# Wavelet mix with projection: the synthesis cut into two half reaches on two row groups of TensorE

**Trace summary.** The page is one execution under the profiler, slowest core; times in us unless marked ns, Lnnn a source line. Parts: engine busy times, 40 slices in busy tenths (PEclk is TensorE's granted clock), DMA queues, the critical chain, the costliest instruction groups (busy, mean ns, idle before and its releaser), DMA issues.

```text
span 304.4 us, 4552 instructions; the slowest of 8 cores (303.2 to 304.4 us)
## 1 busy us (share of the span) xinstructions
PE 293.0 (96%) x1468; PEld 249.7 (82%) x1468; DVE 223.6 (73%) x317; ACT 121.8 (40%) x211; POOL 264.0 (87%) x214
## 2 busy tenths in 40 slices
PE   8699999999999999999999999999999999999990
PEld 3288888888888888888888888888888888888880
DVE  1367877778777787777877788777877778777770
ACT  2534443344434444344433444334443444433230
POOL 3599999999999999999999999999999999998460
PEclk9799999999999999999999999999999999999998
DMA  6999999999999899999898888999889856033127
GB/s 138 341 347 347 343 360 300 310 329 303 361 254 282 280 325 341 347 272 267 291 336 267 270 339 237 286 308 325 252 275 362 243 227 253 0 140 138 59 114 241
DMA packets 12884, 82.26 MB, mean 270 GB/s; under 512 B 1997, under 2 KB 2110, under 8 KB 3134
## 3 DMA queue, kind: packets, MB, share of 16 engines
q1 hardware_dynamic: 8010, 54.60, 56.9%
q10 hardware_dynamic: 4788, 27.35, 25.3%
q0 software_dynamic: 64, 0.03, 0.1%
HBM read 54.71 MB, written 27.26 MB: 269 GB/s over the span
## 4 chain that ended last, share of the span: by engine, by line
POOL 62%; issue 31%; DMA 3%; POOLq 1%; DVE 0%; ACT 0%; PE 0%
POOL x_lo L223 42%; POOL rec_lo L232 20%; DMA w_sb<-w_t 3%; POOLq L222 0%; POOLq L115 0%; DVE xt_sb L386 0%; POOL w_sb L216 0%; ACT x_hi L328 0%; PE proj_ps L287 0%; DVE warm_sb L357 0%; ACT w_hi L342 0%; POOLq L231 0%; DVE w_sb L358 0%
## 5 line engine op out<-in xcount | busy, mean ns | idle before, releaser
L271 PEld LDWEIGHTS rec_ps<-synthesis_sb,coefs_sb 81*128 81x128 f32 x832 | 146.9, 189 | 9.7
L271 PE MATMUL rec_ps<-synthesis_sb,coefs_sb 81*128 81x218 f32 (+2 forms) x832 | 154.6, 328 | 0.0
L232 POOL TENSOR_TENSOR rec_lo<-rec_sb,rec_hi 128x512 fp32r<-128x512 f32 x104 | 132.3, 1272 | 24.9 <-ACT rec_hi L336 24.8
L223 POOL TENSOR_TENSOR x_lo<-x_sb,x_hi 128x512 fp32r<-128x512 f32 x104 | 134.2, 1292 | 6.9 <-ACT x_hi L328 6.9
L336 ACT ACTIVATE rec_hi<-rec_sb 128x512 fp32r<-128x512 f32 x104 | 65.7, 632 | 165.3 <-DVE rec_sb L378 165.3
L378 DVE SCALAR_TENSOR_TENSOR rec_sb<-xt_sb,fine_sb,rec_ps 128x512 f32<-128x512 f32 x104 | 77.7, 747 | 60.1 <-PE rec_ps L271 60.1
L386 DVE SCALAR_TENSOR_TENSOR xt_sb<-proj_ps,bias_sb,xt_sb 128x512 f32<-128x512 f32 x104 | 78.0, 750 | 2.5 <-PE proj_ps L287 1.2
L365 DVE TENSOR_TENSOR coefs_sb<-coefs_ps,scale_sb 81x512 f32<-81x512 f32 x104 | 71.4, 687 | 4.7 <-PE coefs_ps L260 4.7
L328 ACT ACTIVATE x_hi<-x_sb 128x512 fp32r<-128x512 f32 x104 | 63.4, 614 | 0.8 <-DMA x_sb<-x_in 0.8
L255 PE MATMUL coefs_ps<-x_hi,analysis_lo 128*81 128x512 f32 x104 | 54.0, 519 | 1.9 <-ACT x_hi L328 1.9
L260 PE MATMUL coefs_ps<-x_lo,analysis_hi 128*81 128x512 f32 x104 | 41.9, 403 | 0.8 <-POOL x_lo L223 0.8
(11 more groups left out here) (14 smaller groups left out, 7.7 us busy)
## 6 DMA issues: line engine op xcount, KB each, us to landing
xt_sb<-xt_in SPq DMA_DIRECT2D x26, 1024.0 KB, 8.9
x_sb<-x_in SPq DMA_DIRECT2D x25, 1024.0 KB, 9.0
out<-xt_sb ACTq DMA_DIRECT2D x25, 1024.0 KB, 6.5
x_sb<-x_in SPq DMA_DIRECT2D x4, 256.0 KB, 5.5
out<-xt_sb ACTq DMA_DIRECT2D x4, 256.0 KB, 5.7
synthesis_sb<-synthesis_m SPq DMA_DIRECT2D x1, 69.0 KB
analysis_sb<-analysis_m ACTq DMA_DIRECT2D x1, 40.5 KB, 4.4
w_sb<-w_t POOLq DMA_DIRECT2D x2, 16.0 KB, 7.2
```

The lines of the kernel that those rows point to most:

```text
L223: nc.gpsimd.tensor_tensor(x_lo[:, n % SPLIT_SETS, :], x_sb[:, g % X_SLOTS, w, :], x_hi[:, n % SPLIT_SETS, :].bitcast(fp32), ALU.subtract). ...
L232: nc.gpsimd.tensor_tensor(rec_lo[:, i, :], rec_sb[:, i, :], rec_hi[:, i, :].bitcast(fp32), ALU.subtract).then_inc(rec_lo_made, 1)
L271: mm = nc.tensor.matmul(rec_ps[:, n % REC_BANKS, begin:end], coefs_sb[:, g % COEF_SETS, w, p * PAIR:(p + 1) * PAIR], synthesis_sb[:, skip: ...
```

**Old kernel.**

| what | value |
|---|---|
| median of 3 runs | 306.43 us (305.81 to 306.93) |
| the profiled execution's own time | 306.19 us |
| its span, slowest core (4) | 304.4 us |
| spans of the eight cores | 303.2 to 304.4 us |
| granted TensorE clock, eight cores | 0.986 to 0.994 |
| TensorE matmul, busy | 293.0 us (96%) |
| GpSimd, busy | 264.0 us (87%) |
| VectorE, busy | 223.6 us (73%) |
| ScalarE, busy | 121.8 us (40%) |
| DMA | 82.26 MB, mean 270 GB/s; share in the two large queues 56.9% and 25.3% |

**Computes.**

```python
# x: (8, 512, 207, 64) = batch, time, node, channel
sig = x.transpose(0, 2, 3, 1).reshape(-1, T)      # one signal for each batch entry, node and channel
a, details = sig, []
for _ in range(3):
    a, d = _dwt(a)                 # 8 taps, stride 2: low and high band
    details.append(d)
coeffs = [a] + details[::-1]       # 4 components
enh = [c * w[i] for each component i, w by channel]
rec = enh[0]
for d in enh[1:]:
    rec = _idwt(rec[:, :d.shape[-1]], d)
xr = rec.reshape(B, N, D, T).transpose(0, 3, 1, 2)
return x + xr @ proj_w.T + proj_b
```

**Patch.** The 81 coefficients of a window are sorted by their place in time and cut into halves of 40 and 41, which lie on partitions 0 to 39 and 64 to 104 (105 rows with a gap of zeros). Each half has a reach of 130 times, cut to 88 and 82 at the two ends of the signal. TensorE's `synthesise` takes two pairs m, and for each the pair m - 2: for every window it issues the first half of m and then the second half of m - 2, which lie in different row groups and write different banks. The order on TensorE is now by batches of two: two such syntheses, two analyses, two projections; the projection lags the first half by four pairs. The other engines follow the same batches. rec_ps has four banks in place of three, coefs_ps two in place of three; xt_sb has seven slots in place of six, x_hi and x_lo six in place of five. GpSimd still makes all low parts, but for those of windows 1 and 3, which VectorE makes. The load of synthesis_sb moves to ScalarE's queue, the last group's stores to SyncE's, and ScalarE copies w_hi behind its first eight x_hi.

```diff
+HALVES = (40, 41)
+HALF_AT = (0, 64)
+ROWS = HALF_AT[1] + HALVES[1]
+HALF_REACH = ((-42, 88), (46, 176))
+REACH = 130
...
+BATCH = 2
+BATCHES = STEPS // BATCH
+HALF_LAG = BATCH
+PROJ_LAG = 2 * BATCH
+AHEAD = 3 * BATCH
+LEAD = AHEAD + BATCH
...
+XT_SLOTS = 7
+X_BEFORE_XT = 3
+SPLIT_SETS = 6
+COEF_BANKS = 2
 COEF_SETS = 3
-REC_BANKS = 3
+REC_BANKS = 4
...
+VECTOR_X_LOW = (1, 3)
+def analyses_of(b):
+    if b == 0:
+        return range(WINDOWS, AHEAD + BATCH)
+    return range(AHEAD + BATCH * b, min(AHEAD + BATCH * (b + 1), STEPS))
+def pairs_of(b, lag):
+    return range(max(BATCH * b - lag, 0), min(BATCH * (b + 1) - lag, STEPS))
+def windows_to_split(b):
+    return range(LEAD + BATCH * b, min(LEAD + BATCH * (b + 1), STEPS))
...
@@ gpsimd
             for n in range(LEAD):
-                split_low(n)
-            for n in range(STEPS):
-                if n + LEAD < STEPS:
-                    split_low(n + LEAD)
-                split_rec(n)
+                split_x(n)
+            for b in range(BATCHES + 1):
+                for n in windows_to_split(b):
+                    split_x(n)
+                for n in pairs_of(b, HALF_LAG):
+                    split_rec(n)
@@ tensor
-            def synthesise(n):
-                g, p = n // PAIRS, n % PAIRS
-                pe.wait_ge(scaled, (g + 1) * WINDOWS)
-                if n >= REC_BANKS:
-                    pe.wait_ge(mixed, n - REC_BANKS + 1)
-                for w in range(WINDOWS):
-                    begin, end = max(w * WINDOW - BEFORE, 0), min((w + 1) * WINDOW + BEHIND, TIME)
...
-                mm.then_inc(synthesised, 1)
+            def half(m, which, w):
+                g, p = m // PAIRS, m % PAIRS
+                rows = slice(HALF_AT[which], HALF_AT[which] + HALVES[which])
+                first = w * WINDOW + HALF_REACH[which][0]
+                begin, end = max(first, 0), min(first + REACH, TIME)
+                return nc.tensor.matmul(rec_ps[:, m % REC_BANKS, begin:end],
+                                        coefs_sb[rows, g % COEF_SETS, w, p * PAIR:(p + 1) * PAIR],
+                                        synthesis_sb[rows, begin - first:end - first],
+                                        start=which == 0 and w == 0, stop=which == 1 and w == WINDOWS - 1,
+                                        skip_group_check=True)
+            def synthesise(b):
+                for i in range(BATCH):
+                    m, before = BATCH * b + i, BATCH * b + i - HALF_LAG
+                    for w in range(WINDOWS):
+                        if m < STEPS:
+                            if w == 0:
+                                pe.wait_ge(scaled, (m // PAIRS + 1) * WINDOWS)
+                                if m >= REC_BANKS:
+                                    pe.wait_ge(mixed, m - REC_BANKS + 1)
+                            mm = half(m, 0, w)
+                            if w == WINDOWS - 1:
+                                mm.then_inc(half_synthesised, 1)
+                        if before >= 0:
+                            if w == 0:
+                                pe.wait_ge(half_synthesised, before + 1)
+                            mm = half(before, 1, w)
+                            if w == WINDOWS - 1:
+                                mm.then_inc(synthesised, 1)
...
-            for n in range(STEPS + PROJ_LAG):
-                if n < STEPS:
-                    synthesise(n)
-                if n + AHEAD < STEPS:
-                    analyse(n + AHEAD)
-                if n >= PROJ_LAG:
-                    project(n - PROJ_LAG)
+            for b in range(BATCHES + 2):
+                if b <= BATCHES:
+                    synthesise(b)
+                for n in analyses_of(b):
+                    analyse(n)
+                if b == 2:
+                    pe.wait_ge(w_hi_made, 1)
+                    pe.wait_ge(w_lo_made, 1)
+                for n in pairs_of(b, PROJ_LAG):
+                    project(n)
@@ vector
+            split_x(1)
+            split_x(3)
...
                 if n >= REC_SETS:
-                    dve.wait_ge(projected, n - REC_SETS + 1)
+                    dve.wait_ge(rec_lo_made, n - REC_SETS + 1)
...
+            for b in range(BATCHES + 2):
+                for n in pairs_of(b, HALF_LAG):
+                    mix(n)
+                for n in analyses_of(b):
+                    scale(n)
...
+                for n in pairs_of(b, PROJ_LAG):
+                    add_up(n)
```

More of the change, by code:

```diff
@@ L29 @@
 CORE_OF = [16, 16, 32]
-COEFS = sum(HALO_OF) + sum(CORE_OF)
-BEFORE, BEHIND = 42, 48
-REACH = BEFORE + WINDOW + BEHIND
+HALVES = (40, 41)
[3 more added lines that the diff above has]
+REACH = 130
 PAIR = 2 * CHANNELS
@@ L42, with x_lows @@
 STEPS = GROUPS * WINDOWS
+BATCH = 2
[4 more added lines that the diff above has]
+LEAD = AHEAD + BATCH
 X_SLOTS = 4
-XT_SLOTS = 6
-SPLIT_SETS = 5
-COEF_BANKS = 3
+XT_SLOTS = 7
+X_BEFORE_XT = 3
+SPLIT_SETS = 6
+COEF_BANKS = 2
 COEF_SETS = 3
-REC_BANKS = 3
+REC_BANKS = 4
 REC_SETS = 4
 PROJ_BANKS = 2
-AHEAD = WINDOWS + 1
-PROJ_LAG = 2
-LEAD = AHEAD + 2
 WARM_UP = 6
+VECTOR_X_LOW = (1, 3)
[7 more added lines that the diff above has]
+    return range(LEAD + BATCH * b, min(LEAD + BATCH * (b + 1), STEPS))
+def x_lows(n):
+    by_vector = sum(m < n for m in VECTOR_X_LOW)
+    return n - by_vector, by_vector
 DEC_LO = np.array([-0.010597401784997278, 0.032883011666982945, 0.030841381835986965, -0.18703481171888114,
@@ L84, in window_coefficients, with coefficient_rows @@
 def window_coefficients():
-    return [(i, k) for i in range(COARSE) for k in range(CORE_OF[i] + HALO_OF[i])]
+    coefs = [(i, k) for i in range(COARSE) for k in range(CORE_OF[i] + HALO_OF[i])]
+    return sorted(coefs, key=lambda c: ((c[1] + 0.5) / CORE_OF[c[0]] - 0.5 * HALO_OF[c[0]] / CORE_OF[c[0]], c[0]))
+def coefficient_rows():
+    return list(range(HALVES[0])) + list(range(HALF_AT[1], ROWS))
 def constant_matrices():
@@ L103, in constant_matrices @@
     coefs = [(i, inner * CORE_OF[i] + k) for i, k in window_coefficients()]
-    a = np.stack([analysis[i][k, first:first + WINDOW] for i, k in coefs], axis=1).astype(np.float32)
-    s = np.stack([synthesis[i][first - BEFORE:first + WINDOW + BEHIND, k] for i, k in coefs]).astype(np.float32)
+    a = np.zeros((WINDOW, ROWS), np.float32)
+    s = np.zeros((ROWS, REACH), np.float32)
+    for at, (row, (i, k)) in enumerate(zip(coefficient_rows(), coefs)):
+        begin, end = HALF_REACH[at >= HALVES[0]]
+        a[:, row] = analysis[i][k, first:first + WINDOW]
+        s[row] = synthesis[i][first + begin:first + end, k]
+        assert not synthesis[i][:first + begin, k].any() and not synthesis[i][first + end:, k].any()
     return a, s
@@ L128, in wavelet_mix @@
         x_lo = sb("x_lo", [WINDOW, SPLIT_SETS, GROUP], fp32r)
-        coefs_sb = sb("coefs_sb", [COEFS, COEF_SETS, WINDOWS, GROUP])
+        coefs_sb = sb("coefs_sb", [ROWS, COEF_SETS, WINDOWS, GROUP])
         rec_sb = sb("rec_sb", [PAIR, REC_SETS, TIME])
[L131 to L134, removed]
+        analysis_sb = sb("analysis_sb", [WINDOW, ROWS])
+        analysis_hi = sb("analysis_hi", [WINDOW, ROWS], fp32r)
+        analysis_lo = sb("analysis_lo", [WINDOW, ROWS], fp32r)
+        synthesis_sb = sb("synthesis_sb", [ROWS, REACH])
         rec_hi = sb("rec_hi", [PAIR, REC_SETS, TIME], fp32r)
@@ L139, in wavelet_mix @@
         w_lo = sb("w_lo", [PAIR, PAIR], fp32r)
-        comp_sb = sb("comp_sb", [COEFS, CHANNELS])
-        fine_rows_sb = sb("fine_rows_sb", [COEFS, CHANNELS])
-        scale_sb = sb("scale_sb", [COEFS, CHANNELS])
+        comp_sb = sb("comp_sb", [ROWS, CHANNELS])
+        fine_rows_sb = sb("fine_rows_sb", [ROWS, CHANNELS])
+        scale_sb = sb("scale_sb", [ROWS, CHANNELS])
         fine_sb = sb("fine_sb", [PAIR, 1])
@@ L145, in wavelet_mix @@
         warm_sb = sb("warm_sb", [WINDOW, 512])
-        coefs_ps = pb("coefs_ps", [COEFS, COEF_BANKS, GROUP])
+        coefs_ps = pb("coefs_ps", [ROWS, COEF_BANKS, GROUP])
         rec_ps = pb("rec_ps", [PAIR, REC_BANKS, TIME])
@@ L167, in wavelet_mix @@
         hi_made = sem("hi_made")
-        lo_made = sem("lo_made")
+        x_lo_by_pool = sem("x_lo_by_pool")
+        x_lo_by_vector = sem("x_lo_by_vector")
         analysed = sem("analysed")
         scaled = sem("scaled")
+        half_synthesised = sem("half_synthesised")
         synthesised = sem("synthesised")
@@ L185, in load_x @@
                 if g >= X_SLOTS:
-                    sp.wait_ge(lo_made, (g - X_SLOTS + 1) * WINDOWS)
+                    by_pool, by_vector = x_lows((g - X_SLOTS + 1) * WINDOWS)
+                    sp.wait_ge(x_lo_by_pool, by_pool)
+                    sp.wait_ge(x_lo_by_vector, by_vector)
                 sp.dma_start(x_sb[:, s, :, :], x_in[g]).then_inc(x_loaded[s], 16)
@@ L196, in _ @@
                 sp.dma_start(x_sb[:, 0, w, :], x_in[0, :, w, :]).then_inc(first_loaded[w], 16)
[L197 to L205, removed]
+            for g in range(1, X_BEFORE_XT):
```

(89 more changed lines are left out.)

**Estimate beforehand.** TensorE was taken to bound the kernel before, GpSimd after the change. Span 304.4 - 20 (steady stretch) - 3 (start) + 4 (end) = 285 us, about 1.5 us more as time: 287 us, range 278 to 310 us.

**Effect.** Faster: a run takes 7.0% less time than it did.

The kernel took 285.0 us (median; 306.7 us for the kernel before beside it). The ratio of the times is 0.930, with a 95% interval of 0.926 to 0.933. One execution of the four had a whole die at a low clock and is left out of the ratio.

What follows compares the result with a forecast made beforehand.

Steps and rivals of the forecast that it cites:

- The direction: Whole kernel: forecast faster with chance 0.70, the same 0.05, slower 0.25.
- the mechanism: TensorE's synthesis: halves in different row groups run together, so the synthesis falls in proportion to its columns.
- The cost of the synthesis: TensorE, steady stretch: synthesis falls from 1.20 to 0.73 us a step, and the step from 2.72 to 2.25 us.
- up to 2.5 us a step: TensorE's step: allowance above 2.25 us, as sixteen weight loads in place of eight may not hide wholly behind shorter passes.
- GpSimd as the bound, 2.53 us a step: Steady stretch after the change: GpSimd binds, 104 x 2.53 = 263 us, 20 us less than TensorE's 283 us.
- The start 3 us shorter: Start: ScalarE no longer waits for projection weights between first copies, and VectorE takes two low parts; some 3 us less.
- the end 4 us longer: End: pairs come two at a time, projection lags four pairs, GpSimd lacks work, TensorE's chain is longer; some 4 us more.
- the 20 us forecast: Steady stretch: the saving from TensorE's 283 us to GpSimd's 263 us over 104 steps.
- The DMA as the next limit, at 285 us: Whole span: DMA packets fill 82%, about 251 us, which a span of 285 us still holds, though thinly.

**Why the prediction was right, and where its steps missed.**

287 us were predicted and 285.0 us measured. The direction and the mechanism were right; three terms of the sum were off, and that the total came so close is in part luck.

**The main cause.** The change cuts the synthesis of a pair into two halves, on rows 0 to 39 and rows 64 to 104 of TensorE's array (two row groups), and issues their matmuls in turns; each is two passes of TensorE, 32 in a batch. The passes of the two row groups run at the same time, so two halves cost little more than one, and TensorE's batch of two steps fell from 5.44 to 4.95 us: 52 batches, 25.6 us. This is shown three times. With the same halves issued in blocks, so that hardly anything overlaps, 32 passes took 3.39 us in place of 1.98 us and the kernel 387 us. With the synthesis in one piece and all else as changed the kernel took 306.4 us, as before the change (ratio 0.998, 0.995 to 1.001). And in the changed kernel's own last batch 16 passes of one row group alone took 1.94 us. "TensorE: Matmul & The Clock Gate" of the Trainium skill ("The mechanism") says that matmuls in distinct row groups run together and weight loads overlap with them. The trace agrees: in turns a pass of the other row group starts 7 ns away from each pass, and those of one row group keep 112 ns.

**The cost of the synthesis: missed.** The prediction took it as 1.20 us a step and let it fall with the columns to 0.73 us. It became 0.99 us between the same two starts. Two mistakes lie in that term. The 1.20 us were read from start to start and were short of what the synthesis really cost: TensorE's step of 2.72 us holds six big matmuls at 0.233 us, so 1.32 us are the synthesis and its changes; after, 2.47 - 1.40 = 1.07 us. The saving is 0.25 us and not 0.47 us. And a pass doesn't only stream: with 64 times in place of 130 the 32 passes of a batch still took 1.93 us, with 64 stationary columns in place of 128 1.78 us, with both 1.08 us. So the weight load of 128 columns lasts about as long as a stream of 130, and narrowing the reach pays only down to there. The prediction did allow TensorE up to 2.5 us a step, in case the weight loads would not hide; 2.47 us is what it came to.

By "LDWEIGHTS (loading the stationary operand)" on the same page of the skill, a load goes with its columns at 1/1.2 ns each: an estimate of 107 ns for 128 columns and 53 ns for 64. The trace agrees nearly. Passes of one row group were 112 ns apart with 128 stationary columns and 64 moving times, and 58 ns with 64 and 64. Between these two the load's own rows shrank from 188 to 136 ns, by 52 ns, though each row is longer than the estimate.

**GpSimd as the bound, 2.53 us a step: missed by a hair.** On the slowest core TensorE set the pace, at 4.95 us a batch, and GpSimd's 4.98 us was hidden by the lead that it has at the start. Halving one of GpSimd's two kinds of subtraction left the batch at 4.95 us. But on one core, which had the full clock from the start and used up that lead, the batches went at GpSimd's 4.97 to 5.00 us from some 165 us on. And when TensorE was shortened to 4.73 us by 64 stationary columns, the batches went at that pace up to 117 us and then at GpSimd's 4.98 us; with both relieved they stayed at 4.72 us. So the two bounds stand within 1% of each other. The prediction's 2.53 us were 2% above the 2.49 us that GpSimd needs, because they counted the whole of the second subtraction's row, whose end overlaps with the next start.

**The start 3 us shorter, the end 4 us longer: the start missed on the slowest core, the end by its size.** Cut at equal work on TensorE (the start up to the analysis of the ninth window, the end from the analyses of the last two on), the start became 3.6 us longer on the slowest core and 3.7 us shorter on another, so the forecast of the start nearly held where nothing disturbed it; the end became 0.8 to 1.8 us longer. On the slowest core TensorE had stood still for 3.4 us ahead of its third analysis, since the analysis now has two PSUM banks in place of three and VectorE makes a low part, whose data came late, ahead of its first scaling. Its granted clock was then 0.66 from 10 to 30 us, and 1.00 on the other core. Of the 7.3 us between the two, some 2.6 us are there when the stall ends and 4.7 us came at the low clock. The spans of the cores now spread from 277.3 to 283.6 us, and the time counts the slowest. That the stall brings the low clock isn't shown: over the cores longer stalls mostly stand with lower clocks, but not always, and no run kept TensorE busy there.

**The luck.** The steady stretch brought some 5 us more than the 20 us forecast, the start on the slowest core cost some 6.6 us more than forecast and the end some 3 us less. These cancel to within 2 us.

**The DMA as the next limit, at 285 us: held.** Its share was 0.91 from 50 to 250 us. With both bounds taken away (64 times, 64 stationary columns, and GpSimd relieved) a batch first took 4.04 us on TensorE and VectorE, and from some 115 us on waited for data; the kernel took 266 us, and ScalarE waited 50 us for x.

**What to carry to other kernels.**

A matmul that uses less than half of the array's rows can be paired with one of the other row group and costs almost nothing there: in this kernel (fp32, 128 stationary columns) 32 passes in turns took 1.98 us and 16 alone 1.94 us. Issue the two in turns, since the same passes in blocks bring none of it. Price a pass by the longer of its moving stream and its weight load: once the stream is as short as the stationary side is wide, cutting it further gives next to nothing (0.05 us of 1.98 us here). Take an engine's cost of a piece as the whole period less the parts that are known, not from start to start of rows that overlap, and when a new bound lands within 1% of the old, say that both bind. And give a change its own line for the start: a bank fewer and one operation ahead of another are small in the steady stretch and cost the slowest core microseconds here.

**What the runs showed of the hardware that was not expected.**

The clock fell in the steady stretch when the halves stood in blocks. TensorE was busy without a gap all the time, and the view by stretch of that run's core 5 says:

```profile
50.00:350.00 300.00, 300.00 (x1931) 250.07 (x1930) 189.40 (x264) 99.58 (x172) 215.03 (x172) 0.92 0.57 214
```

In the changed kernel, with the same passes in turns, it was 1.00 there, and with the whole synthesis of 81 rows in the same order of batches 1.00 too. Before the falls TensorE ran, in each batch, some 3.4 us of passes that use 40 or 41 rows and one row group at a time. One fall, on the same core: behind the passes the big matmuls start 0.43 us apart in place of 0.23, and the granted clock from 166 to 169 us was 0.50:

```profile
162.51 3.61 PE L329 MATMUL rec_ps<-synthesis_sb,coefs_sb 40*128 40x88 f32 x32
...
166.60 0.63 PE L314 MATMUL coefs_ps<-x_hi,analysis_hi 128*105 128x512 f32 x1
167.02 0.63 PE L321 MATMUL coefs_ps<-x_lo,analysis_hi 128*105 128x512 f32 x1
```

That cost the blocks some 8% beside the lost overlap: at full clock a batch took 6.35 us, and 52 of them would be 330 us of the 384 us span; the mean batch was some 6.8 us. Whether the few rows or the single row group bring the fall, no run separates.
